# Shared-expert weights in four column blocks, attention weights converted later, and the slots moved by one

## The edit

`w1` and `w2` of the shared expert are loaded in four column blocks each, and their halves are made block by block; `w3` is loaded before the attention weights, and its halves are made in four row blocks, the low half of the first by VectorE and of the others by GpSimd. `w3` gets its scale by itself; the attention and router weights get theirs in a third round, with the maxima in slot 0 and the scale and the conversions in slot 1. The first up-projection is issued before the second round of scales. Attention, router, global query, routed-weight maxima and conversions and the scatter each move one slot up; the layer norms stay.

```diff
--- before.py
+++ after.py
@@ -26,26 +26,26 @@
 U_FIRST = B_FIRST * 2 * UH
 U_ALL = B * 2 * UH
 
-S_AT = {0: 2, 1: 7, 2: 12, 3: 17, 4: 22, 5: 49, 6: 54, 7: 59}
+S_AT = {0: 3, 1: 8, 2: 13, 3: 18, 4: 23, 5: 49, 6: 54, 7: 59}
 A_FIRST = 5
 LN_AT = {0: 1, 1: 2, 3: 3, 4: 4, 5: 5, 6: 6, 8: 7}
 NORM_AT = {n + 1: b for n, b in LN_AT.items()}
-XB_AT = {2: 0, 6: 1, 9: 2, 13: 3, 19: 4, 27: 5}
-ROUTER_AT = {6: (0, 1), 11: (6, 7)}
-ROUTER_END = {8: (2, 3, 4, 5)}
+XB_AT = {3: 0, 7: 1, 10: 2, 14: 3, 20: 4, 27: 5}
+ROUTER_AT = {7: (0, 1), 12: (6, 7)}
+ROUTER_END = {9: (2, 3, 4, 5)}
 ROUTER_ORDER = (0, 1, 2, 3, 4, 5, 6, 7)
 ROUTER_BANK = {0: 0, 1: 1, 2: 0, 3: 1, 4: 2, 5: 3, 6: 0, 7: 1}
-G1_END, G2_END, G3_AT, G4_END, G5_AT, G6_AT, G7_AT, G8_AT, G9_AT = 13, 18, 21, 23, 28, 30, 32, 34, 36
-R_SIG, R_BEST, R_HOT, R_PREFIX_AT, R_GROUPS, R_SLOTS, R_GATES, R_TABLE = 12, 13, 14, 16, 16, 18, 20, 21
-MAX_AT = (10, 10, 11, 15, 19, 19, 23, 24, 25, 25, 26, 27, 27, 28, 28, 29)
+G1_END, G2_END, G3_AT, G4_END, G5_AT, G6_AT, G7_AT, G8_AT, G9_AT = 14, 19, 22, 24, 29, 31, 33, 35, 37
+R_SIG, R_BEST, R_HOT, R_PREFIX_AT, R_GROUPS, R_SLOTS, R_GATES, R_TABLE = 13, 14, 15, 17, 17, 19, 21, 22
+MAX_AT = (11, 11, 12, 16, 20, 20, 24, 25, 26, 26, 27, 28, 28, 29, 29, 30)
 MAX_ORDER = (0, 1, 2, 3, 4, 5, 6, 10, 11, 12, 13, 14, 15, 8, 9, 7)
-W_SCALE = 30
-SCATTER_FROM, SCATTER_EACH = 19, 4
+W_SCALE = 31
+SCATTER_FROM, SCATTER_EACH = 20, 4
 
 
 def convert_at(e):
 
-    return max(32, 31 + e)
+    return max(33, 32 + e)
 
 
 RAW_TILES = {10: (0, 2), 11: (2, 8), 12: (8, 14), 13: (14, 20), 14: (20, 26), 15: (26, 32)}
@@ -189,7 +189,7 @@
         c_y = [area(7680 + B_FIRST * 2 * TB * D + b * TB * D, TB, D) for b in range(B_FIRST)]
 
         work = sb("work", [P, 2080 + 2 * KD * SH])
-        w12_raw = work[:, 2080:2080 + 2 * KD * SH].rearrange("p (i k h) -> p i k h", i=2, k=KD)
+        w12_raw = work[:, 2080:2080 + 2 * KD * SH].rearrange("p (q i k c) -> p q i k c", q=UH, i=2, k=KD)
 
         def wpart(lo, n, dt=F32):
             v = work[:, lo:lo + n]
@@ -222,10 +222,10 @@
         ps = ctx.enter_context(nc.psum_tensor("ps", [P, 8, 512], F32))
 
         s = {n: sem(n) for n in (
-            "consts_in bias_in attn_w_in wr_in w1_in w2_in w3_in wkT_in "
+            "consts_in bias_in attn_w_in w1_in w2_first_in w2_second_in w3_in wkT_in "
             "ones_ready pads_ready xs_zeroed "
             "mx_ready mxT_full diag_ready allmax_full scale_ready vector_step "
-            "attn_high attn_low shared_high shared_low w3_low "
+            "attn_high attn_low shared_high shared_low w3_high w3_low first_w3_low "
             "bvb_ready bias_psum bias_ready "
             "ln_var ln_rstd ln_shift xn_made xn_high xn_kept xT0_full xT0_high xT0_low "
             "q_full k_full v_full q_taken k_taken v_taken s_full s_taken s_exp pT_full pT_act pT_dve "
@@ -288,11 +288,13 @@
         @block.sync
         def _(sp):
             sp.dma_start(xr[0], x_rows[0]).then_inc(x_in[0], 16)
-            for i, name in enumerate(("shared_w1", "shared_w2")):
-                sp.dma_start(w12_raw[:, i], a[f"L0_ffn_{name}"].rearrange("o (k p) h -> p (o k) h", p=P)).then_inc(s[f"w{i + 1}_in"], 16)
+            w1_rows, w2_rows = (a[f"L0_ffn_shared_w{i}"].rearrange("o (k p) h -> p (o k) h", p=P) for i in (1, 2))
+            for i, (rows, names) in enumerate(((w1_rows, ("w1_in", "w1_in")), (w2_rows, ("w2_first_in", "w2_second_in")))):
+                for q in range(UH):
+                    sp.dma_start(w12_raw[:, q, i], rows[:, :, q * 256:(q + 1) * 256]).then_inc(s[names[q // 2]], 16)
+            sp.dma_start(w3_raw, a["L0_ffn_shared_w3"].rearrange("o (c p) d -> p (o c) d", p=P)).then_inc(s["w3_in"], 16)
             for i, c in enumerate("qkvo"):
                 sp.dma_start(wa_raw[:, i], a[f"L0_attn_W{c}"].rearrange("(k p) d -> p k d", p=P)).then_inc(s["attn_w_in"], 16)
-            sp.dma_start(w3_raw, a["L0_ffn_shared_w3"].rearrange("o (c p) d -> p (o c) d", p=P)).then_inc(s["w3_in"], 16)
             for b in range(1, 4):
                 sp.dma_start(xr[b], x_rows[b]).then_inc(x_in[b], 16)
             sp.dma_start(wkT, a["Wk_T"].rearrange("(m p) d -> p m d", p=P)).then_inc(s["wkT_in"], 16)
@@ -329,7 +331,7 @@
                 sp.dma_start(arena[:, (e + 1) * EXPERT:(e + 2) * EXPERT], a["routed_w"][e]).then_inc(raw_in[RAW_OF[e]], 16)
 
             x_load(4)
-            sp.wait_ge(s["shared_low"], 2)
+            sp.wait_ge(s["shared_low"], 8)
             for b in range(3):
                 acc_load(b)
             x_load(5)
@@ -459,9 +461,10 @@
             pool.wait_ge(s["consts_in"], 32)
             spread(0)
             keep_rows(0)
-            pool.wait_ge(s["shared_high"], 4)
-            nc.gpsimd.tensor_tensor(w3[1].rearrange("p c d -> p (c d)"), w3_raw.rearrange("p c d -> p (c d)"),
-                                    w3[0].rearrange("p c d -> p (c d)"), ALU.subtract).then_inc(s["w3_low"], 1)
+            for q in range(1, UH):
+                pool.wait_ge(s["w3_high"], 2 * q + 1)
+                nc.gpsimd.tensor_tensor(*(w[:, 2 * q:2 * q + 2, :].rearrange("p c d -> p (c d)") for w in (w3[1], w3_raw, w3[0])),
+                                        ALU.subtract).then_inc(s["w3_low"], 1)
 
             sent = 0
             for n in range(FIRST_SLOT, EARLY_END + 1):
@@ -516,7 +519,7 @@
 
             act.dma_start(cf[:, :], a["const_f32"]).then_inc(s["consts_in"], 16)
             act.dma_start(ch[:, :], a["const_f16"]).then_inc(s["consts_in"], 16)
-            act.dma_start(wr_raw, a["L0_ffn_router_w"].rearrange("(k p) e -> p k e", p=P)).then_inc(s["wr_in"], 16)
+            act.dma_start(wr_raw, a["L0_ffn_router_w"].rearrange("(k p) e -> p k e", p=P)).then_inc(s["attn_w_in"], 16)
             act.dma_start(bqkv[:, :], a["bias_columns"]).then_inc(s["bias_in"], 16)
             act.dma_start(bias_tile[:, 1, :], a["L0_attn_bo"].unsqueeze(0).to_broadcast([P, D])).then_inc(s["bias_in"], 16)
             act.dma_start(eb[:, :], a["L0_ffn_expert_bias"].unsqueeze(0).to_broadcast([P, NE])).then_inc(s["bias_in"], 16)
@@ -609,13 +612,23 @@
                 act.wait_ge(s["xT0_full"], k + 1)
                 ev.activation(xT[:, 0, k, 0:L], ps[:, k, :], ACT.Identity).then_inc(s["xT0_high"], 1)
             act.wait_ge(s["scale_ready"], 1)
-            for i in range(2):
-                ev.activation(w12[0][:, i], w12_raw[:, i], ACT.Identity, scale=scl[:, W_1 + i:W_1 + i + 1]).then_inc(s["shared_high"], 1)
-            act.wait_ge(s["scale_ready"], 2)
-            ev.activation(w3[0][:, :, :], w3_raw, ACT.Identity, scale=scl[:, W_3:W_3 + 1]).then_inc(s["shared_high"], 1)
-            ev.activation(w3_raw, w3_raw, ACT.Identity, scale=scl[:, W_3:W_3 + 1]).then_inc(s["shared_high"], 1)
+
+            def shared_weight_high(q):
+                cols = slice(q * 256, (q + 1) * 256)
+                for i in range(2):
+                    ev.activation(w12[0][:, i, :, cols], w12_raw[:, q, i], ACT.Identity, scale=scl[:, W_1 + i:W_1 + i + 1]).then_inc(s["shared_high"], 1)
+
+            def w3_high(q):
+                rows = slice(2 * q, 2 * q + 2)
+                ev.activation(w3[0][:, rows, :], w3_raw[:, rows, :], ACT.Identity, scale=scl[:, W_3:W_3 + 1]).then_inc(s["w3_high"], 1)
+                if q >= 1:
+                    ev.activation(w3_raw[:, rows, :], w3_raw[:, rows, :], ACT.Identity, scale=scl[:, W_3:W_3 + 1]).then_inc(s["w3_high"], 1)
+
+            for q in range(2):
+                shared_weight_high(q)
 
             def attention_weights_high():
+                act.wait_ge(s["scale_ready"], 3)
                 for i in range(4):
                     ev.activation(wa[0][:, i], wa_raw[:, i], ACT.Identity, scale=scl[:, i:i + 1]).then_inc(s["attn_high"], 1)
                 ev.activation(wr[0][:, :, :], wr_raw, ACT.Identity, scale=scl[:, 4:5]).then_inc(s["attn_high"], 1)
@@ -631,7 +644,7 @@
                 if e == 7:
                     act.wait_ge(s["each_max"], NE)
                 if e == 0:
-                    act.wait_ge(s["scale_ready"], 3)
+                    act.wait_ge(s["scale_ready"], 4)
                 else:
                     act.wait_ge(s["r_low"], e)
                 raw = arena[:, (e + 1) * EXPERT:(e + 2) * EXPERT]
@@ -646,7 +659,16 @@
                 if n + 1 < U_FIRST:
                     silu(n + 1)
                 if n == FIRST_SLOT:
+                    shared_weight_high(2)
                     high(0)
+                    act.wait_ge(s["scale_ready"], 2)
+                    w3_high(0)
+                    shared_weight_high(3)
+                if n == 0:
+                    w3_high(1)
+                    w3_high(2)
+                    w3_high(3)
+                if n == 1:
                     attention_weights_high()
                     zero_rows()
                 if n in NORM_AT:
@@ -864,38 +886,56 @@
                     attention_out(b)
 
             ln(0)
-            for i in range(2):
```

(88 more changed lines are left out.)

## The computation

```python
x = hidden_states                                   # (8, 512, 256) float32
xn = layernorm(x)
shared = (silu(xn @ shared_w1) * (xn @ shared_w2)) @ shared_w3        # hidden size 1024
scores = sigmoid(xn @ router_w)
_, top_idx = top_k(scores + expert_bias, 2)         # 2 of 16 experts for each token
for e in range(16):                                 # hidden size 256
    routed += gate[:, e] * (silu(xn @ routed_w1[e]) * (xn @ routed_w2[e])) @ routed_w3[e]
# attention: 16 heads of 16; windows of 64 tokens at a stride of 128, and one global query
out = x + attention(xn, Wq, Wk, Wv, Wo, biases) + shared + routed
```

## The kernel as it stood

| | |
|---|---|
| median of 3 runs | 677.81 us (677.22 to 677.92) |
| the profiled execution: time, span | 673.56 us, 671.3 us |
| TensorE matmuls, weight loads | 562.5 us (84%), 440.8 us (66%) |
| VectorE, ScalarE, GpSimd | 421.1 us (63%), 322.6 us (48%), 193.3 us (29%) |
| the chain that ended last | TensorE 62%, VectorE 19%, issue 6%, DMA 5%, ScalarE 5% |
| TensorE busy in 0 to 24 us, in 24 to 42.6 us | 3.50 us, 13.17 us |
| TensorE busy in 246 to 256 us | 2.22 us |

### Its profile

How to read it: one execution, slowest core, us unless ns; L and a number is a source line. 1 busy time by engine, 2 the same in 40 slices (tenths; PEclk the granted TensorE clock), 3 DMA queues, 4 the chain that set the end, 5 groups by cost and what they waited for, 6 DMA issues and landing times.

```text
span 671.3 us, 16249 instructions
## 1 busy us (share of the span) xinstructions
PE 562.5 (84%) x6513; PEld 440.8 (66%) x6514; DVE 421.1 (63%) x694; ACT 322.6 (48%) x525; POOL 193.3 (29%) x182
## 2 busy tenths in 40 slices
PE   1487979989799848799989999999999599979670
PEld 1366868868687737578855666666666488868550
DVE  5676885899998847588854333333333146686774
ACT  2556764654444422467744455454554246444410
POOL 4134484010277227720000000000000077777300
PEclk9988997989999988999989999999999699989775
DMA  8699832722153389960205544444441473444314
GB/s 299 239 312 339 167 66 57 234 120 80 41 199 123 126 334 375 331 172 15 49 1 126 126 122 113 125 121 119 119 125 31 141 244 104 135 134 135 87 34 95
DMA packets 106618, 99.30 MB, mean 148 GB/s; under 512 B 62778, under 2 KB 96192, under 8 KB 106560
## 3 DMA queue, kind: packets, MB, share of 16 engines
q1 hardware_dynamic: 89072, 70.80, 36.2%
q0 software_dynamic: 6240, 16.79, 7.7%
q10 hardware_dynamic: 11248, 10.86, 5.2%
HBM read 47.56 MB, written 36.71 MB: 126 GB/s over the span
## 4 chain that ended last, share of the span: by engine, by line
PE 62%; DVE 19%; issue 6%; DMA 5%; ACT 5%; SPq 1%; POOL 0%; DVEq 0%; ACTq 0%
PE ps L1488 16%; PE ps L1320 15%; PE ps L1336 8%; PE ps L1509 8%; DVE arena L782 3%; PE ps L1202 3%; PE ps L1497 3%; DVE softmax_max L789 2%; PE ps L1244 2%; DMA arena<-in_routed_w_dram 2%; PE ps L1233 2%; ACT arena L640 2%; DVE work L837 2%; DVE arena L801 1%; DVE arena L790 1%
## 5 line engine op out<-in xcount | busy, mean ns | idle before, releaser
L1320 PE MATMUL ps<-xn_T,shared_w_high 128*128 128x256 f16 x1024 | 171.6, 282 | 3.4 <-ACT work L578 2.5
L1336 PE MATMUL ps<-shared_w_high,work 128*128 128x256 f16 x512 | 81.8, 285 | 42.8 <-DVE work L848 22.6
L1320 PEld LDWEIGHTS ps<-xn_T,shared_w_high 128*128 128x128 f16 x1024 | 103.2, 101 | 20.1 <-ACT work L578 2.8
L1488 PE MATMUL ps<-arena,work 128*128 x480 | 111.7, 383 | 4.6 <-issue 3.2
L1118 DVE SCALAR_TENSOR_TENSOR work<-ps,w_derived,work 128x256 f32<-128x256 f32 x80 | 38.5, 484 | 107.9 <-ACT work L696 107.9
L1320 PE MATMUL ps<-xn_T,shared_w_low 128*128 128x256 f16 x512 | 101.9, 282 | 0.0
L1336 PEld LDWEIGHTS ps<-shared_w_high,work 128*128 128x128 f16 x512 | 48.8, 101 | 57.1 <-DVE work L848 24.7
L1488 PEld LDWEIGHTS ps<-arena,work 128*128 128x128 f16 x480 | 47.3, 99 | 54.2 <-issue 7.2
L578 ACT ACTIVATE work<-ps,w_inv 128x512 f32<-128x512 f32 x64 | 43.9, 685 | 72.5 <-PE ps L1320 72.1
L832 DVE SCALAR_TENSOR_TENSOR work<-ps,w_derived,work 128x512 f32<-128x512 f32 x64 | 47.8, 747 | 42.4 <-PE ps L1320 24.3
L485 POOL DMA_INDIRECT rows_by_slot<-arena,slots x64 | 64.1, 1002 | 26.1 <-issue 19.0
(11 more groups left out here) (214 smaller groups left out, 864.5 us busy)
## 6 DMA issues: line engine op xcount, KB each, us to landing
arena<-in_routed_w_dram SPq DMA_DIRECT2D x29, 768.0 KB, 6.5
rows_by_slot<-zeros ACTq DMA_DIRECT2D x1, 10240.0 KB, 37.9
routed_by_slot<-work SPq DMA_DIRECT2D x40, 256.0 KB, 2.2
arena<-in_x_by_place_dram SPq DMA_DIRECT2D x8, 512.0 KB, 8.8
work<-in_x_by_place_dram SPq DMA_DIRECT2D x8, 512.0 KB, 4.3
plus_shared<-work SPq DMA_DIRECT2D x6, 512.0 KB, 4.3
arena<-plus_shared SPq DMA_DIRECT2D x6, 512.0 KB, 6.2
out_dram<-arena SPq DMA_DIRECT2D x18, 128.0 KB
```

Of the source, the lines that this page charges most:

```text
L1320: i = mm(ps[:, bank, jc * 256:(jc + 1) * 256], w12[w][:, i2, k, c * P:(c + 1) * P], xT[:, x, k, at_:at_ + 256], start=(j == 0 and k == 0), ...
L1336: i = mm(ps[:, 7, t * D:(t + 1) * D], s_hh[x][u % 2][:, at_:at_ + P], w3[w][:, 2 * j2 + jc, :], start=(j2 == 0 and j == 0 and jc == 0 and ...
L1488: i = mm(ps[:, j, :], r_xT[q][:, x, k, j * P:(j + 1) * P], weights_at(experts[j], w * EXPERT + k * 2 * RH, 2 * RH), start=(n == 0 and k == ...
```

## Expected

VectorE bounds the ramp; after the stall TensorE sets the pace up to the routed-weight conversions, whose chain ends the first part. Sum: +4.5 - 3.9 - 0.7 - 0.9 = -1.0, giving 676.8 us, range 673.4 to 680.2.

## On the chip

Slower: a run takes 2.0% more time than it did.

The change makes the kernel slower: 690.59 us median of 4 runs (688.98 to 692.49) against 677.51 us (676.41 to 677.92) of the kernel before; the ratio is 1.0197, with a 95% interval of 1.0167 to 1.0226. The profiled execution took 688.98 us, with a span of 687.1 us (before: 673.56 and 671.3).

The account below looks back on a forecast made before the run.

Parts of the forecast that it names:

- The ramp: Start of the kernel: first shared product 3.0 us earlier, first Q projection at 47.1 us, 4.5 later, with one slot more done.
- everything tied to a slot comes 4.5 us later: From the ramp up to the stall where VectorE waits 8.30 us for a staged expert: slot-tied work 4.5 us later.
- the -3.9: Stall around slot 28: TensorE does one more down and up inside it, taking 3.9 us off.
- the -0.7: End of the stall around slot 28: TensorE resumes 0.7 us sooner.
- The chain of the 16 conversions: End of the first part: the conversions of the routed weights end it, and their chain keeps its length.
- The remaining short waits for staged experts (-0.9): Short waits, about 1.6 us in all, lose some 0.9, since their loads hang on slots that did not move.
- the strongest way to lose: TensorE's extra slot not hidden in the stall; conversion chain ends some 3 us later, about 680; slower by over 0.2%: 0.29.

## Afterwards

### Why the prediction was wrong

Forecast was 676.8 us, slightly faster, in a range up to 680.2; measured was 690.59 us for 677.51, a ratio of 1.0197. The first part of the kernel is a program in slots: in each, TensorE does one up-projection (24 matmuls) and one down-projection (12) of the shared expert, and after every fourth slot VectorE adds the shared sum to the output, for which TensorE's next down-projection waits. The change moved most other work one slot up and left the layer norms and these sums in place. That move is the main cause. With the slot tables alone moved, the kernel before took 692.61 us for 676.30 (1.0229); with only the new loading and converting of the weights, on the old slots, 679.06 us (1.0024, with an interval of 0.9991 to 1.0056).

- **The ramp: sign right, size about right.** Forecast: the first shared product 3.0 us earlier (2.1 measured, 22.18 for 24.29 us), and the first Q projection at 47.1 us, so that the early start leaves nothing (48.08 measured). Loading and converting in blocks moves TensorE's first matmul, but VectorE's chain up to the attention weights got a third scale round, a maximum and a norm ahead of it, and ends at 46.77 us for 42.54, 4.2 us later. That was the forecast's reason, and 4.5 its size. The projection itself did not wait for it: TensorE was still at the matmuls of its extra slot.
- **From the first softmax on: a term that the sum did not have, and the largest.** The forecast said that everything tied to a slot comes 4.5 us later, up to TensorE's long stall near 250 us, where VectorE waits for a staged expert (a routed expert's weights on their way into memory on the chip) and TensorE for VectorE. That held for the first softmax (4.7) and not for the second (10.4), nor for the exponential of the global query ahead of the stall (12.3). I moved the slots as a rigid block, while the layer norms, the shared sums after each fourth slot and their waits do not move with them. The old table has its first two softmaxes in slots 2 and 7, the two that hold no norm; the new one has them in 3 and 8, which do. In slot 3 the norm stood behind the softmax on VectorE, the bias add (2.31 us) behind the norm's small operations (1.38 and 0.20) on GpSimd, and the shared sum behind that: TensorE waited 7.90 us, then took 2.74 us for a down-projection of 1.31 at the lower clock. Not all of that is extra, as the kernel before pauses 3.98 us near there, for a reason that its profile does not show. Moving just the two norms to the slots before brought the changed kernel from 690.59 to 683.43 us, about half of the loss; moving just the bias add, to 689.72. Sums and softmaxes meet more often, too: before, only row 1's softmax shared a slot with a shared sum; now rows 0 and 4 do.
- **A softmax and a norm in one slot are not bad as such.** Both norms put on the softmax slots of the kernel before left it at 676.29 us (ratio 1.0002). There, too, the bias add came behind the norm, at 66.28 us for 58.80, but the sum that needs it stands a slot later, and TensorE did not wait for it.
- **The stall near slot 28: the -3.9 and the -0.7 were a mistake in the sum.** The forecast took off a slot's work (3.9) that TensorE would do inside the stall, and 0.7 for resuming sooner. It was right that TensorE would do that work there: it waited 8.36 us instead of 10.25. But the conversions of the 16 experts' weights to float16 halves start in slot 33 instead of 32, so from the end of the stall there are as many slots to go as before. TensorE being a slot ahead at the stall does not start them sooner; I counted a gain in shared products as a gain in the conversions. Measured, the exponential ahead of the stall is 12.3 us later, and the first conversion 15.7 us later. Most of that step of 3.4 us is a further collision: the scale round of the routed weights moved to slot 31, which holds a shared sum, and TensorE waits 2.93 us for it (1.25 us at that scale round before).
- **The end: a slot more shows as a wait.** The chain of the 16 conversions kept its length, as forecast (68.9 us from the start of the first high half to the end of the last low half before, 69.6 after). But it now ends a slot after TensorE's last work: TensorE waits 7.35 us for it instead of 3.20, 4.15 us more, which agrees with a slot (3.9 us). The wait is still 7.35 us in the changed kernel with norms and bias add moved off the softmax slots, whose ratio to the kernel before is 1.0086 (1.0054 to 1.0119).
- **The remaining short waits for staged experts (-0.9): right, and without effect.** VectorE's fell from 1.64 us in all to 0.90. TensorE had not waited behind those of the kernel before, so it gained nothing.

The forecast named a late conversion chain as the strongest way to lose, at about 680 us. The chain did end the first part late, but the stated reason, a stall that hides nothing, gives only the single slot.

How the 13 us split is shown only in part. About half is the norms' slots, by the run that moved only them (690.59 - 683.43 = 7.2 us). With the bias add moved as well the kernel took 681.97 us. In its profiled execution TensorE's own work ends at 343.36 us, as in the kernel before (343.59), and what is left is the last wait, longer by 4.15 us, about a slot. By medians 5.7 us are left (681.97 - 676.30). No run put the conversions alone back, so the price of that slot is not isolated. The new ramp is not shown to cost anything. Alone it measured 2.8 us by medians, not clear of noise, and on the moved slots the kernel with it (688.98 to 692.49 us) was no slower than the one without it (689.19 to 696.90 us). The step of 3.1 us between the softmax of row 4 and the exponential has a new wait of TensorE in it, 2.34 us for the shared sum of slot 23, where that softmax now stands; no run tested it.

### What to carry to other kernels

In a program scheduled by slot numbers, a table cannot be moved by one as if it were rigid: list, for each engine, what shares a slot before and after, with everything that did not move (here the norms and the sum of each fourth slot), and follow whatever the next wait of the busiest engine needs through all queues. What ends a phase has its own slot number: if that moves up, expect the phase to get longer by a slot unless something else gets shorter by as much. And an earlier first matmul was worth nothing here, as the last thing that the ramp prepares did not come earlier too.

### What the runs showed of the hardware

A VectorE subtraction of two SBUF operands (128x512, float32 to float16) takes 0.68 to 0.69 us alone and up to 2.64 us when a GpSimd `tensor_tensor` runs at the time: at 59.05 us in the kernel before it lasts 0.55 us beyond the end of GpSimd's 2.34 us operation, that is, it looks held for nearly all of that operation. The softmax passes, which read PSUM, keep their 1.21 to 1.23 us beside GpSimd's 2.35 us (62.30 and 62.39 us in the kernel with the norms moved). The Trainium skill, "SBUF — State Buffer", section "🔬 SBUF: two separate sides", states that VectorE and GpSimd share a port pair under an exclusive lock held for a whole instruction, which a VectorE operation with two SBUF inputs contends for when the GpSimd operation reads SBUF; these durations agree. It had a use here. With both norms put on the softmax slots of the kernel before, a norm of about 2 us stood in front of the subtraction, the subtraction took 0.69 us instead of 2.64, and it ended at 62.00 us for 61.69.

The runs of one kernel can spread more than the first three of before did: the kernel with norms and bias add moved ran from 677.44 to 687.00 us in 10 runs, and its profiled execution was the fastest of them. So a single trace was used for the shape of a chain and the medians for its price.
